# Graph attention with LayerNorm: entity pieces on two DMA queues, two entity sums placed later in TensorE's stream, and two filler matmuls

### What does this kernel compute?

```python
Wh = item_embs @ W
We = entity_embs @ W
scores = (Wh @ a1)[:, None] + (We @ a2)[None, :]
e = jnp.where(scores > 0, scores, ALPHA * scores)
e = jnp.where(adj > 0, e, NEG_BIG)
attention = jax.nn.softmax(e, axis=1)
h_prime = attention @ entity_embs + item_embs
x = _layernorm(x + jax.nn.elu(h_prime), axis=-1)     # item_embs is x
```

### Which lines change?

Three things are moved and one is added. The entity pieces were loaded by ScalarE's queue (the first) and SyncE's (the other four); now pieces 0, 2 and 4 are on ScalarE's queue and 1 and 3 on SyncE's. The third entity sum stood ahead of the spread of `end`, and now stands behind it and the first `top` matmul. The fourth stood behind the counts of the first group, and now stands behind the matmul that makes `s1p`. Two filler matmuls on constants, which write a bank that later work overwrites, stand between the reach counts and the level counts of the first group.

```diff
-ENT_AT = -2
+ENT_AT = -1
...
+FILL = 2
...
         @block.sync
         def _(sp):
             sp.dma_start(wa[:, :], w_a).then_inc(w_loaded, 16)
-            for n in range(1, NP):
+            for n in range(1, NP, 2):
                 sp.dma_start(ent[:, PIECE[n], :], ent_rows[:, PIECE[n], :]).then_inc(ent_loaded[n], 16)
             sp.dma_start(xt[:, :], x_t).then_inc(xt_loaded, 16)
...
         @block.scalar
         def _(act):
-            act.dma_start(ent[:, PIECE[0], :], ent_rows[:, PIECE[0], :]).then_inc(ent_loaded[0], 16)
+            for n in range(0, NP, 2):
+                act.dma_start(ent[:, PIECE[n], :], ent_rows[:, PIECE[n], :]).then_inc(ent_loaded[n], 16)
             nc.scalar.preload_act_table_set("natural_log_exp_and_others")
...
             add_entities(0)
             add_entities(1)
-            add_entities(2)
             pe.wait_ge(end_made, 1)
             pe.wait_ge(ident_bf_made, 1)
             nc.tensor.matmul(lev[:, 0:P], end[:, 0:1].to_broadcast([P, P]), ident_bf[:, :], start=True, stop=True).then_inc(end_spread, 1)
             pe.wait_ge(wa_col_made, 1)
             pe.wait_ge(xt_loaded, 16)
             nc.tensor.matmul(top[:, :], wa_col[:, 0:1].to_broadcast([F, P]), xt[:, :], start=True, stop=False, skip_group_check=True)
+            add_entities(2)
...
             count_all(0)
+            warm(FILL)
             count_levels(0)
-            entities_at(-2)
             for n in range(2):
                 first_level_row(n)
             nc.tensor.matmul(s1p[:, :], wa_col[:, 0:1].to_broadcast([F, P]), xt[:, :], start=True, stop=True).then_inc(s1p_mm, 1)
```

### What did one profiled run look like?

How to read it: one execution, slowest core, us unless ns; L and a number is a source line. 1 busy time by engine, 2 the same in 40 slices (tenths; PEclk the granted TensorE clock), 3 DMA queues, 4 the chain that set the end, 5 groups by cost and what they waited for, 6 DMA issues and landing times.

```text
span 67.8 us, 898 instructions; the slowest of 8 cores (66.1 to 67.8 us)
## 1 busy us (share of the span) xinstructions
PE 56.2 (83%) x220; PEld 21.1 (31%) x220; DVE 52.8 (78%) x125; ACT 44.4 (66%) x116; POOL 32.6 (48%) x39
## 2 busy tenths in 40 slices
PE   2949997649995999999999799998999999993000
PEld 1232422114431344234433153332234235561000
DVE  3054887672188997998999994899999999979850
ACT  3400381463385997999995979738959999915220
POOL 5009970000000006999996990079999990222200
PEclk9999999985699999999999999999999999999995
DMA  0798999999999999999912000000000000000001
GB/s 0 138 193 167 221 158 155 155 157 160 177 167 164 155 172 169 169 172 167 164 34 77 0 0 0 0 0 0 0 5 0 0 0 0 0 0 0 26 13 44
DMA packets 2469, 5.72 MB, mean 84 GB/s; under 512 B 352, under 2 KB 1120, under 8 KB 2464
## 3 DMA queue, kind: packets, MB, share of 16 engines
q0 software_dynamic: 1152, 4.19, 39.5%
q1 hardware_dynamic: 1168, 1.34, 9.1%
q10 hardware_dynamic: 144, 0.13, 0.7%
HBM read 9.73 MB, written 0.13 MB: 146 GB/s over the span
## 4 chain that ended last, share of the span: by engine, by line
PE 32%; DVE 19%; DMA 18%; issue 13%; POOL 7%; ACT 6%; SPq 1%; DVEq 0%; POOLq 0%; ACTq 0%
PE numer L798 16%; DMA adj<-adj_t 13%; POOL m_wall L311 7%; PE numer L819 6%; DMA ent<-ent_rows 5%; DVE m_wall L399 5%; DVE z L490 5%; PE absent L753 4%; ACT prob L651 3%; PE turned L702 3%; DVE wall L356 2%; DVE m_row L367 1%; DVE m_row L375 1%; DVE m_wall L381 1%; SPq L279 1%
## 5 line engine op out<-in xcount | busy, mean ns | idle before, releaser
L311 POOL TENSOR_TENSOR m_wall<-m_row,wall 128x512 bf16<-128x512 bf16 x20 | 25.1, 1288 | 20.6 <-DVE m_row L375 16.4
L798 PE MATMUL numer<-prob,ent 128*65 128x512 f32 x52 | 24.9, 600 | 0.5 <-ACT prob L651 0.5
L651 ACT ACTIVATE prob<-z,s_bias 128x512 f32<-128x512 f32 x26 | 18.0, 718 | 3.7 <-DVE z L490 3.7
L490 DVE SCALAR_TENSOR_TENSOR z<-s1p,s_kink,m_wall 128x512 f32<-128x512 f32 x26 | 18.5, 741 | 1.1 <-POOL m_wall L311 1.0
L579 ACT ACTIVATE thermo<-steps_row,s_next 128x128 bf16<-128x128 bf16 x30 | 9.9, 391 | 2.3 <-DVE s_next L436 2.3
L798 PEld LDWEIGHTS numer<-prob,ent 128*65 128x65 f32 x52 | 6.2, 137 | 11.0 <-ACT prob L651 6.4
L753 PE MATMUL absent<-wall,thermo 128*128 128x512 bf16 x32 | 8.8, 406 | 0.9 <-DVE wall L356 0.9
L702 PE MATMUL turned<-ent,ones 128*128 128x512 f32 x8 | 7.7, 1096 | 1.0 <-DMA ent<-ent_rows 1.0
L356 DVE TENSOR_SCALAR wall<-adj 128x2048 bf16<-128x2048 bf16 x8 | 5.8, 729 | 2.2 <-DMA adj<-adj_t 2.2
L301 POOL DMA_DIRECT2D adj<-adj_t x8 | 4.4, 596 | 3.6 <-DMA ent<-ent_rows 3.6
L342 DVE TENSOR_TENSOR ent_wa<-ent,aux 128x256 f32<-128x256 f32 (+3 forms) x5 | 2.9, 582 | 3.8 <-PE aux L709 2.1
(11 more groups left out here) (110 smaller groups left out, 58.4 us busy)
## 6 DMA issues: line engine op xcount, KB each, us to landing
adj<-adj_t POOLq DMA_DIRECT2D x8, 512.0 KB, 17.3
ent<-ent_rows SPq DMA_DIRECT2D x1, 325.0 KB, 5.8
ent<-ent_rows SPq DMA_DIRECT2D x1, 260.0 KB, 5.1
ent<-ent_rows SPq DMA_DIRECT2D x1, 195.0 KB, 6.9
ent<-ent_rows ACTq DMA_DIRECT2D x1, 130.0 KB, 2.2
ent<-ent_rows SPq DMA_DIRECT2D x1, 130.0 KB, 3.6
xt<-x_t SPq DMA_DIRECT2D x1, 128.0 KB, 6.9
xr<-x_rows SPq DMA_DIRECT2D x1, 128.0 KB, 2.0
```

Of the source, the lines that this page charges most:

```text
L311: nc.gpsimd.tensor_tensor(m_wall[:, t % YR, :], m_row[:, g % 2, :], tile_of(wall, t), ALU.add).then_inc(m_wall_by_pool, 1)
L490: nc.vector.scalar_tensor_tensor(out=z[:, t % ZR, :], in0=s1p[:, :], scalar=s2_kink[:, t:t + 1], in1=m_wall[:, t % YR, :], op0=ALU.max, op ...
L651: nc.scalar.activation(prob[:, t, :], z[:, t % ZR, :], ACT.Exp, bias=s2_bias[:, t:t + 1]).then_inc(prob_made, 1)
L798: mm = nc.tensor.matmul(numer[g % 2][0:FE, :], ent[:, t, :], prob[:, t, :], start=t == START[g], stop=t == START[g + 1] - 1, skip_group_ch ...
```

### What were the times without the change?

| | |
|---|---|
| median of 3 runs | 71.09 us (70.85 to 71.24) |
| the profiled execution's own time | 70.36 us |
| its span, slowest core | 67.8 us (cores: 66.1 to 67.8) |
| granted clock, mean by core | 0.943 to 0.966 |
| PE (TensorE matmul) busy | 56.2 us, 83% |
| DVE (VectorE) busy | 52.8 us, 78% |
| ACT (ScalarE) busy | 44.4 us, 66% |
| POOL (GpSimd) busy | 32.6 us, 48% |

### Did it help?

The edit cost 3.0% of the run time.

The kernel after took 72.94 us (median of 4, 72.63 to 73.19), before 71.02 us (median of 4). The ratio is 1.0299, 95% interval 1.0243 to 1.0356: 3% slower. The profiled execution took 72.70 us; its slowest core spans 70.1 us, the others 65.6 to 69.4. Before they lay between 66.1 and 67.8, so the change set the cores apart as well. The ratios in this text leave disturbed executions out and the medians and spreads don't, so the two can differ, and where hardly any undisturbed execution was left for a kernel no ratio is given.

A forecast was written before the change was run, and what follows sets the result against it. The kernel was taken to wait first for data, then for TensorE. Clock 0.74, level rows about 0.3 and some idle time closed, less 0.5 new idle, gave about 1.0 us: 70.1 us, range 69.4 to 71.1.

The forecast's parts named there:

- Step 1: Entity loading: two queues give back some 0.8 us of VectorE's 1.24 us wait for the third piece; `end` near 10.2.
- Step 2: Adjacency loads: the first, which sets the start of the counts, hardly moves, as the DMA engines are full at 1.05.
- Step 3: Before and during the first counts: third sum and fillers keep 2.4 GHz; four counts take 1.02 us, not 1.76, 0.74 less.
- Step 4: First level row: waits for its Sign alone, not the last entity sum's 1.71 us; could start 1.8 us earlier.
- The sum: TensorE's total gain: 0.74 us on counts, about 0.3 on level rows, idle time closed, less 0.5 new idle: about 1.0.
- idle time closed: TensorE: some of its idle time goes away, a part of the 1.0 us gain given no size of its own.
- The strongest other way: `end` no earlier, third sum ends near 14.4, level counts pushed to 15.3, moved sum delays the second group: 71.7 us.

The follow-up runs named there:

- the order alone: The kernel after with its entity pieces back on the queues of before: 71.37 us, ratio 1.0106; once more on another chip 71.43 us, ratio 1.0088.
- earlier adjacency loads: The kernel after, with GpSimd waiting for the first entity piece in place of the second before issuing the adjacency loads: 72.25 us, ratio 1.0214.
- the queues alone: The kernel before with only the entity pieces alternating between two queues: 72.27 us beside 71.23, ratio 1.0188.
- later adjacency loads: The kernel before, with GpSimd waiting for the third entity piece in place of the second before issuing the adjacency loads: 72.63 us beside 71.23.

### Why was the prediction wrong?

It forecast 70.1 us, 1.0 us faster; the kernel took 72.94 us beside 71.02, 3.0% slower, and in a second comparison on another chip 72.19 beside 71.12, 2.0% slower.

**The main cause** is the second queue. With the entity pieces on two queues, the second piece takes 5.8 us to land in place of 3.6, and both the entity scores and the issue of the adjacency loads wait for it. Taking the two queues away again and leaving the new order of the sums brought the kernel from 72.19 us (71.81 to 72.84) to 71.43 (70.89 to 71.93), so the queues make 0.76 us of the 1.07 us between before and after on that chip. With the third entity sum back ahead of the spread of `end` they made 0.81 us between the medians (72.95 beside 72.14). The smaller part is the new order of the sums with the fillers. It was to give about 1.0 us; alone on the kernel before it cost 0.31 us between the medians (71.43 beside 71.12), by the ratio 0.9% (1.0045 to 1.0132).

**Step 1, two queues give 0.8 us and `end` comes near 10.2 us: wrong in sign.** The third and fifth piece were moved by the same DMA engines from the other queue at the same time. That this is what delays the second one is shown by the kernel after with the third and fifth held back until the second has landed: the second then took 3.3 to 3.7 us on the eight cores. (That kernel took 77.37 us all the same, as a held piece then landed late beside the adjacency loads.) VectorE multiplies the pieces in order, so in the kernel after it stood idle until 7.22 us, and its whole chain came later: `end` was made at 11.56 us for 10.97 before. The wait for the third piece, 1.24 us before, did vanish, but only because a longer one stood ahead of it. The Trainium skill, "DMA: Bandwidth & Descriptors", section "Queues, rings and completion order", says that each DMA engine goes round the queues that have work, packet by packet. By that rule a second queue gives no bandwidth, it divides what there is, and the trace agrees: 5.8 us for 3.6.

**Step 2, the adjacency loads hardly move: wrong.** The argument was that the DMA engines are full anyway. It left out that GpSimd issues these loads only once the second entity piece has landed, so they went out at 7.50 us in place of 5.24, and in the gap the engines had less to do (66 GB/s between 13.0 and 14.5 us, where 161 was read before). On the slowest core the first walls started at 15.20 us for 13.79. This costs time on cores where TensorE is not late itself: core 5 of the kernel after ran `top`, the third sum, the fillers and the first counts at full speed, yet TensorE waited 1.21 us ahead of those counts, for walls that VectorE started at 15.83 us, and the core ended at 69.4 us. With the adjacency loads issued at 3.2 to 3.7 us such cores ended at 65.4 to 66.7 us. The time still stayed, 72.25 us beside 72.19, because in the same execution the cores with TensorE at half speed ended at 69.2 to 69.6. Two delays stand side by side, either of which alone brings a core to 69 us and more, and the time is that of the slowest of eight cores, so mending this one gave nothing.

**Step 3, the third sum and the fillers keep the clock at 2.4 GHz and save 0.74 us on the counts: wrong on the cores that set the time.** In the first profile of the kernel after, the counts did take 1.05 us in place of 1.76, but the half speed moved behind them: `s1p` took 2.01 us and the last sum and the second counts ran at half speed too. In the second comparison the half speed came ahead of the counts: on the slowest core (69.3 us) `top` took 2.07 us in place of 1.12, the third sum 2.07 and the two fillers some 0.8, so that the counts started at 16.80 us in place of 14.54 and took 1.91.

What the third sum had done in its old place can be read from the kernel before (start us, busy us, engine, line, operation, idle before and releaser), slowest core:

```profile
5.08 5.80 PE L702 MATMUL turned<-ent,ones 128*128 128x512 f32 x6 [0.96 <-DMA ent<-ent_rows]
...
11.22 0.25 PE L717 MATMUL lev<-ident_bf,end 128*128 128x128 bf16 x1 [0.34 <-DVE end L424]
...
11.40 1.12 PE L720 MATMUL top<-xt,wa_col 64*128 64x512 f32 x2
```

The first three sums are six matmuls in 5.80 us, where two take 1.13 us at full speed: they run at half speed, no other engine waits for them there, and `top` behind them runs at full speed. With the third sum moved, four are left ahead of `top`, and then `top` often ran at half speed as well. In five profiled executions with the third sum behind the spread (the kernel after twice, the order alone twice, and earlier adjacency loads) it took 1.2 us or more on 24 of 40 cores, and on all eight of the kernel with pieces held back; in five with it ahead (the kernel before, the queues alone, later adjacency loads, and the third sum put back with either queues) on 4 of 40. The idle time for the second piece is not what makes the difference. With the queues alone changed it was as long (2.55 to 3.40 us) as in the kernel after (2.43 to 3.63), and `top` took 1.12 us on all eight cores, as here on the slowest:

```profile
7.71 5.21 PE L703 MATMUL turned<-ent,ones 128*128 128x512 f32 x6 [3.23 <-DMA ent<-ent_rows]
...
12.90 1.12 PE L721 MATMUL top<-xt,wa_col 64*128 64x512 f32 x2
```

So the place of the third sum has a large part in the speed of `top`. That it also decides the time is not shown: with the third sum alone put back, `top` was at 1.12 us on seven of eight cores, but the kernel took 72.14 us beside 71.32 before. Two of its cores then had `s1p` and the last sum at half speed, 2.07 us each, and ended at 69.4 and 69.7 us beside 66.1 to 66.7 on the others. The Trainium skill, "TensorE: Matmul & The Clock Gate", Part 1 on the clock gate, says that 1.2 GHz is the state that TensorE is in by default and that activity releases it; the six matmuls at half speed with `top` at full speed behind them agree.

**Step 4, the last sum's move frees the first level row.** The sign was right: the level row followed the Sign by itself, with the new idle time of about 0.5 us that was forecast (0.63 us). Where neither half speed nor late walls came in the way, cores ended as forecast or better: 65.4 to 66.7 us in the kernel with early adjacency loads, where the cores of before lay between 66.1 and 67.8. But the last sum and `s1p` now stand between the level rows and the second counts, and where they fell into half speed they took 2.07 us each, one behind the other.

**The sum.** It added 0.74 us for the clock on the counts and 0.3 for the level rows, took off 0.5 of new idle time, and reached 1.0 us only with some 0.5 us of "idle time closed", for which it named no row. The 0.74 is the term that failed on the side of the clock; the idle time grew instead, on the slowest core from 0.96 to 2.47 us ahead of the first sum alone. The forecast also reasoned on one core, while the time is that of the slowest of eight, and with half of the cores at half speed there is always one of them.

**The strongest other way** named one of the mechanisms, a third sum that delays the counts, but sized it with matmuls at full speed: level counts at 15.3 us and 71.7 us in all, where 16.80 and 72.2 to 72.9 us were measured. It had nothing of the queues but an `end` that comes no earlier.

**What stays open.** How the queues' 0.76 us divides between late walls and the later `end` with TensorE's half speed was not measured, as no kernel removed both. Why one core has the half speed under `top`, another under `s1p` and a third in neither place is not known. Whether the last sum's move and the fillers gain or lose by themselves was not settled; the fillers were not run apart.

### What carries over to other kernels?

A transfer that other work is chained to (here the second piece, which scores and adjacency issue both wait for) should have the DMA engines to itself; spreading later pieces over a second queue delays it. A resource that is full in the profile doesn't make a late issue harmless, nor does an early one help where a second delay of the same size stands beside it. And work that looks misplaced can be what harmlessly takes TensorE's low stretch: before moving it, look at how long its matmuls take where they stand, price what comes behind it at half speed, and do so on the slowest of all cores and not on one.

### What did the runs show of the hardware beyond this?

The granted clock and the durations do not always agree. On the slowest core of the order alone the stretches read 1.00 (us; PE, PEld, DVE, ACT, POOL; PEclk, DMA, GB/s), while `top` and the third sum in them took 2.07 us each, against 1.12 us on other cores, and the counts 1.91 against 1.02:

```profile
11.00:13.00 2.00, 2.00 (x4) 0.50 (x3) 1.45 (x7) 0.71 (x3) 0.00 (x0) 1.00 1.03 131
13.00:14.50 1.50, 1.50 (x3) 0.63 (x3) 0.69 (x1) 1.15 (x4) 0.00 (x0) 1.00 1.07 169
14.50:16.30 1.80, 1.80 (x9) 0.63 (x8) 0.62 (x7) 0.00 (x0) 0.00 (x0) 1.00 1.00 162
16.30:18.70 2.40, 1.77 (x6) 0.35 (x4) 0.69 (x1) 0.88 (x3) 0.00 (x0) 1.00 1.08 172
```

The core's mean clock reads 0.981, with over 6 us (10.98 to 17.7) at half speed in stretches that read 1.00; matmuls of one shape, compared by duration, show it. Elsewhere the two do agree: 0.50 under the `s1p` of 2.01 us in the first profile of the kernel after. The Trainium skill, "TensorE: Matmul & The Clock Gate", Part 1, warns that the clock gate's trace events have been seen to be unreliable on trn2, and this trace agrees.

ScalarE's queue took 12.06 us for 195 KB when the piece went out at 5.42 us, as GpSimd began to issue eight adjacency loads of 512 KB each; over the eight cores of that execution the same piece took 3.1 to 12.2 us. In the kernel after, where it went out ahead of those loads, it took 6.1 us on the slowest core.
